# Gate rows copied by transfers, first image's jobs regrouped, a tap moved from TensorE to VectorE, and GpSimd splitting attention maxima

## What was changed

The row of gates is finished as one 128 x 512 operation on ScalarE, and sixteen transfers of 64 KB copy it to all partitions; before, four matmuls with a row of ones did so, each with an exponential behind it. The jobs of the first image's output, norm and denominators take the step numbers 20 to 29, before 20 to 33. One tap (index 5) moves from TensorE to VectorE. In layer 2 the second pass runs 14 periods behind the first, before 13. From phase 4 on VectorE reduces and negates a phase's maxima in one instruction, GpSimd makes the two parts, and VectorE transposes them after the first reduction of the next phase.

```diff
-PE_TAPS = (1, 5, 7)
-DVE_TAPS = (0, 2, 3, 6, 8)
+PE_TAPS = (1, 7)
+DVE_TAPS = (0, 2, 3, 5, 6, 8)
...
-AHEAD = 13
+AHEAD = 14
+POOLED = 4
...
             if u % 4 == 3:
                 acn.append(acn[-1] + (1 if nb == 3 else 2))
         QK1, V1, G1, G2 = 5, 13, 18, 19
-        DEN, BC, HB, CEN, VAR = {20: 0, 22: 1, 24: 2, 26: 3}, {21: 0, 23: 1, 31: 2, 33: 3}, {25: 0, 28: 1}, {27: 0, 30: 1}, {29: 0, 32: 1}
+        DEN, HB, CEN, VAR = {20: 0, 21: 1, 22: 2, 23: 3}, {24: 0, 25: 1}, {26: 0, 27: 1}, {28: 0, 29: 1}
         order, slot, taken, at, ends = l2_order()
         conv_end = len(PE_TAPS) - 1
         PJ = (4, 6, 4, 6)
...
                     load_table(rb, half, 0, NH)
             sp.dma_start(cst[:, C:], io["cst"][:, C:]).then_inc(sem("in_cst"), 16)
             sp.dma_start(w2[:, :], io["w2"]).then_inc(sem("in_w2"), 16)
+
+            sp.wait_ge(sem("sig"), 1)
+            for t in range(NT):
+                for k in range(4):
+                    sp.dma_start(gate[32 * k:32 * k + 32, t, :], gz[32 * t:32 * t + 32, :]).then_inc(sem("gates"), 16)
 
             def max_rows(m):
                 b, pr, qh = phase(m)
...
                     if i == 0:
                         pe.wait_ge(sem("gz"), 1)
                         pe.wait_ge(sem("in_cst"), 16)
-                    elif i < 3:
-                        pe.wait_ge(sem("sig"), i)
                     else:
-                        pe.wait_ge(sem("yg"), 1)
+                        pe.wait_ge(sem("lnd"), i)
                     denominator(i)
-                elif s in BC:
-                    t = BC[s]
-                    if t < 2:
-                        pe.wait_ge(sem("gl"), 1)
-                        pe.wait_ge(sem("lnd"), t + 1)
-                    elif t == 2:
-                        pe.wait_ge(sem("cenb"), 2)
-                    else:
-                        pe.wait_ge(sem("lv"), 2)
-                    mm(ps[:, 7, :], ones[32 * t:32 * t + 1, :], gz[32 * t:32 * t + 1, :]).then_inc(sem("gb"), 1)
                 elif s in HB:
                     t = HB[s]
                     pe.wait_ge(sem("og0"), 2 * t + 2)
-                    pe.wait_ge(sem("lnd" if t == 0 else "cenb"), 3 if t == 0 else 1)
+                    pe.wait_ge(sem("lnd" if t == 0 else "yg"), 4 if t == 0 else 1)
                     mm(ps[:, 7, :], pwg[0], og(2 * t), stop=False)
                     mm(ps[:, 7, :], pwg[1], og(2 * t + 1), start=False).then_inc(sem("hb"), 1)
                 elif s in CEN:
                     t = CEN[s]
                     pe.wait_ge(sem("y0"), t + 1)
                     if t == 0:
-                        pe.wait_ge(sem("lnd"), 4)
+                        pe.wait_ge(sem("yg"), 2)
                     else:
-                        pe.wait_ge(sem("lv"), 1)
+                        pe.wait_ge(sem("cenb"), 1)
                     mm(ps[:, 7, :], cen, ysum[:, t, :]).then_inc(sem("cen"), 1)
                 elif s in VAR:
                     t = VAR[s]
                     pe.wait_ge(sem("sq"), t + 1)
                     if t == 0:
-                        pe.wait_ge(sem("yg"), 2)
+                        pe.wait_ge(sem("cenb"), 2)
                     else:
-                        pe.wait_ge(sem("sig"), 3)
+                        pe.wait_ge(sem("lv"), 1)
                     mm(ps[:, 7, :], avg, sqs(0, t)).then_inc(sem("var"), 1)
 
             pe.wait_ge(sem("in_w0"), 16)
...
             pe.wait_ge(sem("acc0"), acn[-1])
             denominator(4)
             denominator(5)
-            pe.wait_ge(sem("kd"), len(PE_TAPS))
+            pe.wait_ge(sem("taps_ready"), 1 + len(PE_TAPS))
 
             def tap(t, k, bank):
                 i = PE_TAPS[k]
...
                     last = tap(t, k, t)
                 last.then_inc(sem("conv"), 1)
             denominator(6)
-            pe.wait_ge(sem("sig"), NT)
+            pe.wait_ge(sem("lv"), 2)
             denominator(7)
             pe.wait_ge(sem("in_w2"), 16)
             pe.wait_ge(sem("lnd"), 8)
...
                     i = DEN[j]
                     act.wait_ge(sem("den"), i + 1)
                     nc.scalar.activation(rec(i), ps[:, 7, :], ACT.Ln).then_inc(sem("lnd"), 1)
-                elif j in BC:
-                    t = BC[j]
-                    act.wait_ge(sem("gb"), t + 1)
-                    nc.scalar.activation(gate[:, t, :], ps[:, 7, :], ACT.Exp, scale=-1.0).then_inc(sem("sig"), 1)
                 elif j in CEN:
                     t = CEN[j]
                     act.wait_ge(sem("cenb"), t + 1)
...
             def rest0(j):
                 if j == G2:
                     act.wait_ge(sem("ge"), 1)
-                    nc.scalar.activation(gz, gz, ACT.Ln, bias=ones[:, 0:1]).then_inc(sem("gl"), 1)
+                    nc.scalar.activation(gz, gz, ACT.Ln, bias=ones[:, 0:1]).then_inc(sem("ge"), 1)
+                    act.wait_ge(sem("ge"), 2)
+                    nc.scalar.activation(gz, gz, ACT.Exp, scale=-1.0).then_inc(sem("sig"), 1)
                 elif j in DEN:
                     i = DEN[j]
                     act.wait_ge(sem("lnd"), i + 1)
...
         def _(dve):
             v = nc.vector
 
+            def widest_of(m):
+                dve.wait_ge(sem("p1"), 8 * m + 8)
+                if m > POOLED:
+                    dve.wait_ge(sem("split"), 2 * (m - POOLED))
+                v.tensor_reduce(widest[:, :], mx[:, 16 * (m % 2):16 * (m % 2) + 16].rearrange("p (k g) -> p g k", k=2), AXIS.X, ALU.max, negate=True).then_inc(sem("widest"), 1)
+
             def maxima(m, bank):
                 w = ps[:, bank, 0:8]
                 dve.wait_ge(sem("p1"), 8 * m + 7)
                 dve.wait_ge(sem("p8"), m + 1)
-                v.tensor_reduce(w, mx[:, 16 * (m % 2):16 * (m % 2) + 16].rearrange("p (k g) -> p g k", k=2), AXIS.X, ALU.max).then_inc(sem("m16"), 1)
-                dve.wait_ge(sem("m16"), m + 1)
+                v.tensor_reduce(w, mx[:, 16 * (m % 2):16 * (m % 2) + 16].rearrange("p (k g) -> p g k", k=2), AXIS.X, ALU.max).then_inc(sem("parted"), 1)
+                dve.wait_ge(sem("parted"), 2 * m + 1)
                 if m:
                     dve.wait_ge(sem("turned"), m)
-                v.tensor_scalar(split_max[:, :, 0], w, -1.0, None, ALU.mult).then_inc(sem("zhi"), 1)
-                dve.wait_ge(sem("zhi"), m + 1)
+                v.tensor_scalar(split_max[:, :, 0], w, -1.0, None, ALU.mult).then_inc(sem("parted"), 1)
+                dve.wait_ge(sem("parted"), 2 * m + 2)
                 v.scalar_tensor_tensor(split_max[:, :, 1], w, -1.0, split_max[:, :, 0].bitcast(F32), ALU.mult, ALU.subtract).then_inc(sem("p1"), 1)
                 dve.wait_ge(sem("p1"), 8 * m + 8)
+                turned(m)
+
+            def turned(m):
+                if m >= POOLED:
+                    dve.wait_ge(sem("split"), 2 * (m - POOLED) + 2)
                 if m > 1:
                     dve.wait_ge(sem("rows_in"), 64 * (m - 1))
                 v.transpose(turned_max[:, m % 2, :].rearrange("p (q x) -> p q x", q=4),
...
                 if kind == "first":
                     dve.wait_ge(sem("s1_2"), taken[e])
                     o = 16 * (i // 8 % 2) + 8 * (i % 2) + i // 2 % 4 * 2
-                    v.tensor_reduce(mx[:, o:o + 2], ps[:, bank:bank + 2, :], AXIS.X, ALU.max).then_inc(sem("p1" if i % 8 < 7 else "p8"), 1)
+                    v.tensor_reduce(mx[:, o:o + 2], ps[:, bank:bank + 2, :], AXIS.X, ALU.max).then_inc(sem("p1" if i % 8 < 7 or i // 8 >= POOLED else "p8"), 1)
                     if i % 8 == 7:
-                        maxima(i // 8, bank)
+                        if i // 8 < POOLED:
+                            maxima(i // 8, bank)
+                        else:
+                            widest_of(i // 8)
+                    if i % 8 == 0 and i // 8 > POOLED:
+                        turned(i // 8 - 1)
+                    elif i == PERIODS - 1:
+                        turned(PH - 1)
                 elif kind == "split":
                     high2(i)
                 elif kind == "gated":
                     dve.wait_ge(sem("hb"), 4)
-                    dve.wait_ge(sem("sig"), 4)
+                    dve.wait_ge(sem("gates"), 256)
                     v.scalar_tensor_tensor(x2[:, TOK:T].rearrange("p (b n) -> p b n", b=2), ps[:, 4:6, :], pbe, gate[:, 2:4, :],
                                            ALU.add, ALU.mult).then_inc(sem("yg"), 2)
 
...
 
             def gated0(t):
                 dve.wait_ge(sem("hb"), t + 1)
-                dve.wait_ge(sem("sig"), t + 1)
+                dve.wait_ge(sem("gates"), 256)
                 v.scalar_tensor_tensor(x2[:, tile(t)], ps[:, 7, :], pbe, gate[:, t, :], ALU.add, ALU.mult).then_inc(sem("yg"), 1)
 
             def job0(j):
...
                     turned0(s - 1)
                 if s - 2 in VAR:
                     if VAR[s - 2] == 0:
-                        dve.wait_ge(sem("pad0"), 1)
+                        dve.wait_ge(sem("taps_ready"), 1)
                     norm0((VAR[s - 2],))
```

(27 more changed lines are left out.)

## The program it belongs to

```python
# layer 0: neighbourhood attention (7x7 window, 8 heads), gated, with a layer norm
out = softmax(q . k_window + bias) @ v_window @ proj_w + proj_b
gate = sigmoid(relu(x @ g1_w + g1_b) @ g2_w + g2_b)      # one number per token
y = layernorm(x + out * gate) * ln_g + ln_b
# layer 1: depthwise 3x3 convolution, centre tap left out, plus its input
y = depthwise3x3(y, kernel with centre 0) + y
# layer 2: full attention of 1024 queries on keys padded by reflection, 8 heads
p = softmax(q @ k.T); y = gamma * (p @ v) + y
```

## Baseline

| what | before |
|---|---|
| time, median of 3 runs | 511.07 us |
| the profiled execution | 510.95 us, span 509.1 us |
| busy: TensorE, VectorE, ScalarE, GpSimd | 481.4, 375.4, 347.4, 106.1 us |
| row maxima, first pass (L1491) | 128 instructions, 1214 ns each |
| exponentials, second pass (L1335) | 256 instructions, 598 ns each |
| transfers of 64 KB into the stack | 2.4 us from issue to landing |
| chain that ended last | TensorE 61%, VectorE 27%, ScalarE 6% |

### Profiler output for the unedited kernel

One profiled execution on the slowest core, in us unless ns is written; L12 is line 12 of the kernel. 1 busy time (PEld: TensorE's weight loads), 2 busy tenths in 40 slices (PEclk: granted clock), 3 DMA queues, 4 the chain that ended last, 5 costly groups with the idle time before them and its releaser, 6 DMA issues.

```text
span 509.1 us, 10593 instructions
## 1 busy us (share of the span) xinstructions
PE 481.4 (95%) x4078; PEld 268.6 (53%) x4078; DVE 375.4 (74%) x739; ACT 347.4 (68%) x671; POOL 106.1 (21%) x103
## 2 busy tenths in 40 slices
PE   5899999999999799999999999999999899798997
PEld 2676676665434233343333433336664586656885
DVE  2456765556758889889799999995546456758996
ACT  2788888988644578778788888892766517347452
POOL 4010000132378399230203000050370000000000
PEclk9999999999999789999999999999999999699999
DMA  8900000000001410023143000005000000000001
GB/s 274 423 22 2 1 3 1 2 1 2 1 0 21 80 28 3 1 44 62 24 72 56 2 3 3 1 3 217 1 3 2 1 1 0 0 1 1 12 31 41
DMA packets 6801, 18.42 MB, mean 36 GB/s; under 512 B 2912, under 2 KB 3040, under 8 KB 6368
## 3 DMA queue, kind: packets, MB, share of 16 engines
q1 hardware_dynamic: 6752, 17.76, 12.4%
HBM read 11.86 MB, written 1.05 MB: 25 GB/s over the span
## 4 chain that ended last, share of the span: by engine, by line
PE 61%; DVE 27%; ACT 6%; issue 3%; DMA 1%; POOL 0%; SPq 0%; DVEq 0%; ACTq 0%; POOLq 0%
PE ps L468 52%; DVE mx L1491 21%; PE ps L644 7%; ACT r_p L1149 1%; ACT r_p L1151 1%; DVE hidlo L1781 1%; DVE r_tab L1474 1%; ACT r_p L1335 1%; DMA xt<-in_xT 1%; ACT r_p L1185 1%; DVE r_p L1698 0%; DVE ps L1464 0%; DVE r_prt L1702 0%; POOL x L1898 0%; DVE split_maxr L1468 0%
## 5 line engine op out<-in xcount | busy, mean ns | idle before, releaser
L1491 DVE TENSOR_REDUCE mx<-ps 128x2 f32<-128x1024 f32 x128 | 151.6, 1214 | 13.5 <-PE ps L468 13.1
L1335 ACT ACTIVATE r_p<-ps 128x512 f32<-128x512 f32 x256 | 138.6, 598 | 28.8 <-PE ps L468 21.5
L468 PE MATMUL ps<-r_p,r_v 128*32 128x256 f32 (+3 forms) x1344 | 94.7, 367 | 0.6 <-ACT r_o L1339 0.5
L468 PE MATMUL ps<-stkr 57*128 57x512 f32 x384 | 84.0, 460 | 2.4 <-ACT r_prt L1313 0.9
L1568 DVE CUSTOM_DVE_ANT_0 r_p<-ps,r_tab 128x209 f32<-128x209 f32 (+1 forms) x128 | 45.0, 401 | 31.7 <-PE ps L468 31.7
L468 PEld LDWEIGHTS ps<-stkr 57*128 57x128 f32 x384 | 35.6, 189 | 53.7 <-ACT r_p L1335 33.8
L1177 ACT ACTIVATE r_p<-r_p,mx 128x209 f32<-128x209 f32 (+1 forms) x128 | 57.4, 486 | 6.9 <-DVE mx L1568 6.6
L468 PEld LDWEIGHTS ps<-r_p,r_v 128*32 128x32 f32 (+3 forms) x1344 | 28.2, 109 | 49.7 <-ACT r_p L1335 24.1
L644 PEld LDWEIGHTS ps<-cst,r_p 128*95 128x95 f32 (+2 forms) x320 | 35.9, 148 | 17.7 <-issue 8.5
L644 PE MATMUL ps<-cst,r_p 128*95 128x128 f32 (+2 forms) x320 | 43.8, 276 | 1.5 <-ACT r_p L1185 1.0
L1453 ACT ACTIVATE r_stk<-ps,vec 128x512 f32<-128x512 f32 x32 | 21.6, 690 | 18.8 <-PE ps L468 18.0
(11 more groups left out here) (207 smaller groups left out, 756.1 us busy)
## 6 DMA issues: line engine op xcount, KB each, us to landing
r_tab<-in_tab SPq DMA_DIRECT2D x4, 836.0 KB, 13.8
r_tab<-in_w SPq DMA_DIRECT2D x1, 2688.0 KB, 9.1
stkr<-nhi SPq DMA_DIRECT2D x32, 64.0 KB, 2.4
cst<-in_cst SPq DMA_DIRECT2D x1, 1252.5 KB, 20.0
r_tab<-in_tab SPq DMA_DIRECT2D x2, 532.0 KB, 6.7
r_tab<-in_tab SPq DMA_DIRECT2D x1, 1064.0 KB, 10.1
xt<-in_xT SPq DMA_DIRECT2D x4, 256.0 KB, 6.8
stkr<-nlo SPq DMA_DIRECT2D x16, 64.0 KB, 2.4
```

Source lines behind the costliest of these rows:

```text
L468: return nc.tensor.matmul(out, lhsT, rhs, start=start, stop=stop, **kw)
L1335: nc.scalar.activation(pa2[:, u % 12, :], ps[:, l2_bank(u), :], ACT.Exp).then_inc(sem("exp2"), 1)
L1491: v.tensor_reduce(mx[:, o:o + 2], ps[:, bank:bank + 2, :], AXIS.X, ALU.max).then_inc(sem("p1" if i % 8 < 7 else "p8"), 1)
```

## A guess before measuring

TensorE was taken to set the pace from the first layer's end, and VectorE never to idle in the third layer's attention, phases 8 to 14. Minus 5, minus 3, plus 2, about minus 6, gave 505 us, range 501 to 509.

## On the chip

The edit saved 0.51% of the run time.

The changed kernel took 509.54 us (median of 20 runs, 506.07 to 513.11) against 512.14 us (507.28 to 516.57, 20 runs): a ratio of 0.9949, 95% interval 0.9931 to 0.9967, about 2.6 us less. Six were forecast. Measured again later it took 508.80 us against 512.31, ratio 0.9926 (0.9897 to 0.9954). Each ratio is estimated from single executions, the fast ones alone, and need not equal the quotient of the two medians. The profiled execution took 510.39 us, span 508.6 us.

The account below looks back on a forecast made before the run.

Parts of the forecast that it names:

- the price of the four matmuls that broadcast the gate rows: First layer: four gate-row broadcasts leave TensorE, about 0.85 us each among other matmuls, so 3.4 us saved.
- The condition named for a slower kernel: Gate transfers several us late stall VectorE, and GpSimd's queue holds the transposition back in several phases: 514 us, chance 0.06.
- The tap: First layer: one tap over two tiles leaves TensorE, saving 1.8 us; VectorE gets a sixth tap of 1.3 us.
- the 7 forecast: First layer: VectorE's taps begin about 7 us earlier, as the second tile's norm no longer comes last.
- the cheaper work on the maxima: Attention: VectorE's maxima work falls from 0.96 to about 0.5 us; 0.3 us for each of some ten phases, minus 3.
- the fourteenth period: Attention: second pass one period further behind costs one period alone on each side for one shared, about plus 0.9 us.
- the one stall: Attention: four scalings of x2 hold GpSimd for 2.71 us where it must split phase 9's maxima, plus 1 us.

## Afterwards

### Why the prediction was wrong

**The main cause.** The direction was right and the size was not: 2.6 us measured, 6 forecast. The step that failed is the price of the four matmuls that broadcast the gate rows. I held that TensorE sets the pace of the first layer's pipeline, because it leads the chain of waits, and so took 0.85 us for each, 3.4 in all. The stretch of units, from the gate row's first exponential to the last unit's end, went from 47.40 to 47.13 us: 0.3 us, and 1.1 us in an execution in which the clock did not fall. Where the steps did get shorter, TensorE afterwards stood waiting for ScalarE. Three things took the rest, each seen in a kernel that kept the gate transfers but left the other jobs at their old steps:

- Only the two long steps in the middle got shorter when their broadcasts went, from 4.33 to 3.61 us and from 4.00 to 3.52: 1.2 us for both. Each broadcast also had an exponential on ScalarE, which ran there back to back with the next copy, and 0.95 of the 1.2 us are the places of these two exponentials. TensorE stood idle for 0.78 and 0.52 us where the matmuls had been, and waited for ScalarE. So the gain there came in the main from ScalarE's work. That is a reading of the two traces: no kernel was run that drops the matmuls and keeps the exponentials.
- The other two broadcasts stood in steps near the end, where the work passes from ScalarE's exponentials to TensorE's turning and back to ScalarE's copy, and each engine waits for the other. One step took 2.96 us with and without its broadcast, and the stretch behind it, with the other, 4.11 us both times. Taking them out gave nothing.
- The gate row now gets its last exponential in one piece on ScalarE: that step went from 3.69 to 4.36 us, 0.67 us lost. The forecast had no term for ScalarE at all.

Moving the jobs together, into consecutive steps, lengthens four middle steps by 1.6 us against the spread order (14.53 to 16.11) and shortens the end by 1.3 (4.11 to 2.85), so that nothing is left for the units at the clock that this trace had; in the execution that kept its clock they took 46.27 us against 47.07. Of the loss, 1.0 us falls on steps 21 to 23. A denominator now stands in every step from 20 to 23, with two operations on ScalarE for each, and ScalarE was busy for 15.69 of the 15.97 us of these steps. The other 0.6 us fall on step 24, where TensorE has no idle time and does the two matmuls of a projection instead of one for a denominator.

The counter-test put four matmuls of the same size back into the emptied last steps. The units took 47.35 us in both executions, 1.1 us longer than the execution of the changed kernel at full clock and 0.2 longer than the one whose clock fell, and not 3.4. The first two were free, the last two cost 1.0 us, because they stand directly ahead of the denominators that end the stretch.

The condition named for a slower kernel, gate transfers that land late, did not come about. The last was issued at 103.4 us and such a transfer took 2.0 us to land, so all were there at about 105.4 us, not 103; VectorE first used a gate row at 109.46 us, after a wait for TensorE.

**The tap was priced right, but not alone.** 1.8 us were forecast for one tap less on TensorE, and the stretch from the last unit to the projection fell from 9.84 to 8.13 us, 1.7. That needs the regrouped jobs as well. With the tap moved and the jobs at their old steps the stretch took 9.42 us, 0.4 less than before: VectorE began its taps 0.66 us behind the last unit's end, as before, and the projection waited 2.31 us for it. In the changed kernel it began them 1.43 us ahead of that end and was done in time. In the trace's time that is 134.58 us, only 0.5 us earlier than before instead of the 7 forecast: the taps stand in VectorE's queue behind the copy for the last unit, which TensorE had not delivered.

**Layer 2 gave more than forecast.** I put 3 us on the cheaper work on the maxima, and 2 us against it for the fourteenth period and the one stall: about 1 net. With layer 2's change alone the part from the third transposition of maxima to the last took 139.37 us against 142.38, and the end 0.95 us more, so 2.0 net; all of layer 2 fell by 2.5 in the profile of the changed kernel. The stall is 1.27 us as forecast at 1, and a second one of 0.57 us, at the last phase, was not forecast. A phase went from 10.34 to 9.91 us, 0.43 us less where I took 0.3: I had added a little to TensorE's 9.9 us for eight periods, and a phase now takes just that. The end's 0.95 us is the size that I gave the fourteenth period; that it is that period was not run alone.

**The clock was left out.** Layer 3, which nobody touched, took 159.92 us in the profile before and 162.07 in the one after, 162.26 in a second one. TensorE's granted clock from 435 to 445 us was 0.63 before and 0.50 in both, which is the lower of its levels, 1.2 GHz instead of 2.4. Over the eight traces of all kernels layer 3 goes with its clock: where the mean from 425 to 455 us was 0.94 it took 158.3 to 158.7 us, at 0.89 and 0.83 160.0 and 159.9, at 0.77 162.1 to 162.3. The mean clock of 28 executions of the changed kernel was 0.974, of 42 of the kernel before 0.980. In 20 executions of the changed kernel 0.019 of mean clock went with 7.0 us (0.982 at 506.07 us, 0.963 at 513.11), so by an estimate from these two the 0.006 are worth some 2 us, the fall near 130 us included.

The stretches add up as follows, in one execution each: 0.3 in the units, 1.7 at the taps and 2.5 in layer 2, less 2.2 in layer 3, is 2.3 us; in the second execution 1.1 + 1.7 + 2.6 less 2.3, 3.1 us. The medians fell by 2.6 us (1.7 to 3.5) and, measured again, by 3.5. The sums leave out the start of the kernel, which was 1.85 and 0.34 us later than in the one trace of the kernel before; with it the spans differ by 0.5 and 2.8 us. So the agreement holds for the medians only if that start is chance. Against the forecast, the units fell short by 3.1 us (0.8 of it by the fall of the clock there), layer 3's clock took 2.2, and layer 2 gave 1.5 more. An estimate from the same figures is that the change without any loss of clock would be worth 5.3 us (1.1 + 1.7 + 2.5).

Ahead of the local fall near 130 us TensorE had stood idle for 1.43 us, waiting for ScalarE. The Trainium skill, "TensorE: Matmul & The Clock Gate", section "What's actually happening", says that a monitor in the hardware sets the clock by how busy TensorE has been of late. The traces agree as far as this: in both executions with the steps filled, where the longest such wait was 0.38 us, the clock stayed at 1.00 from 128 to 136 us, and with the first layers' change alone, after a wait of 1.44 us, it fell again. But one execution of the changed kernel kept it after the same 1.43 us, so in these traces the clock fell after idleness of this size in two of three.

**What stays open.** Why the changed kernel loses clock in layer 3, 300 us later, is not explained, nor whether the change brings it about. With only the first layers' change or only layer 2's it took 158.54 and 158.71 us, with both and the last steps filled 159.99 and 158.32, with both and the jobs spread 162.25. One execution each is little, the kernel before has one trace, and no kernel was run that moves layer 3 in time and nothing else.

### What to carry to other kernels

Work taken off an engine is worth the time that the step around it gets shorter, and that differs from step to step in one pipeline: compare steps with and without a job, by the start of an operation that occurs once in each, before pricing a removal at its duration. A job often has a part on a second engine, here an exponential behind each matmul: look in each step which engine has no idle time, since an engine that leads the chain of waits over a long stretch may still be paced by another. And where an engine with a gated clock is made idle, look at its granted clock in every stretch behind the change, also in those that were not touched.

### What the runs showed of the hardware

The granted clock can differ between executions of one kernel at the same place: from 128 to 136 us it was 0.79 and 0.78 in one execution of the changed kernel and 1.00 in another, with the same wait of 1.43 us ahead of it. At the lower level eight turning matmuls took 1.98 us and at the full one 1.11. The whole run follows: in the 20 first executions of the changed kernel the fastest, 506.07 us, had a mean clock of 0.982 and the slowest, 513.11 us, one of 0.963. GpSimd's small operations are nearly as quick as VectorE's at this size: 0.19 and 0.20 us for 128 x 8 elements, where VectorE took 0.17 us for each of the same two steps.
